# Attention with gated experts: the keys cut into tiles of 128, 128 and 105 in place of three overlapping tiles of 121

**Trace summary.** One profiled execution on the slowest core, in us unless ns is written; L12 is line 12 of the kernel. 1 busy time (PEld: TensorE's weight loads), 2 busy tenths in 40 slices (PEclk: granted clock), 3 DMA queues, 4 the chain that ended last, 5 costly groups with the idle time before them and its releaser, 6 DMA issues.

```text
span 867.2 us, 24659 instructions
## 1 busy us (share of the span) xinstructions
PE 809.1 (93%) x8306; PEld 654.3 (75%) x8306; DVE 559.2 (64%) x1348; ACT 527.4 (61%) x1185; POOL 401.5 (46%) x451
## 2 busy tenths in 40 slices
PE   2689799999999999999999999998898999999997
PEld 2567577777777777777777787765697989989986
DVE  2366366576667666766676667666658678686775
ACT  3246366566666666766676666656465666666654
POOL 5444344445444544554555454501354454554643
PEclk9789799899999999999999999998799999999999
DMA  3998976677768886778687778750001101011000
GB/s 104 183 182 234 176 162 139 132 168 169 174 137 174 167 173 135 177 160 179 133 184 168 164 147 176 159 106 11 25 12 30 45 1 50 1 48 48 0 25 24
DMA packets 93617, 101.48 MB, mean 117 GB/s; under 512 B 35384, under 2 KB 86912, under 8 KB 90496
## 3 DMA queue, kind: packets, MB, share of 16 engines
q1 hardware_dynamic: 93572, 100.89, 53.3%
HBM read 71.39 MB, written 29.21 MB: 116 GB/s over the span
## 4 chain that ended last, share of the span: by engine, by line
PE 74%; DVE 13%; DMA 4%; SPq 3%; issue 3%; POOL 2%; ACT 0%; DVEq 0%; POOLq 0%
PE psum L943 14%; PE psum L956 11%; PE psum L880 10%; PE psum L1069 7%; PE psum L932 7%; PE psum L897 7%; PE psum L1055 7%; PE psum L984 3%; PE psum L914 3%; DVE negmax L681 3%; DVE probs L837 2%; DMA qs<-mrow 2%; PE psum L966 2%; PE psum L1042 1%; DVE xn L792 1%
## 5 line engine op out<-in xcount | busy, mean ns | idle before, releaser
L681 DVE TENSOR_REDUCE negmax<-psum 100x1 f32<-100x361 f32 x512 | 266.1, 531 | 175.2 <-PE psum L880 172.1
L532 ACT ACTIVATE probs<-psum 121x400 f32<-121x400 f32 x384 | 188.0, 505 | 97.2 <-PE psum L943 96.6
L880 PE MATMUL psum<-ks,qs 96*100 96x361 bf16 x512 | 163.1, 329 | 12.4 <-DMA qs<-qscr 9.1
L943 PE MATMUL psum<-qs,ks 98*121 98x100 bf16 x1536 | 160.8, 228 | 6.0 <-DMA qs<-mrow 4.5
L943 PEld LDWEIGHTS psum<-qs,ks 98*121 98x121 bf16 x1536 | 123.1, 137 | 55.0 <-issue 45.7
L488 POOL TENSOR_TENSOR sq_lo<-sq,sq_hi 128x512 fp32r<-128x512 f32 (+2 forms) x84 | 98.7, 1176 | 109.3 <-ACT sq_hi L632 109.3
L956 PE MATMUL psum<-probs,vs 120*32 120x100 f32 (+1 forms) x3072 | 141.0, 263 | 0.5 <-ACT probs L532 0.5
L837 DVE SCALAR_TENSOR_TENSOR probs<-psum,cw,probs 128x256 f32<-128x256 f32 x200 | 83.4, 476 | 56.0 <-PE psum L1069 55.3
L956 PEld LDWEIGHTS psum<-probs,vs 120*32 120x32 f32 (+1 forms) x3072 | 61.6, 109 | 60.2 <-issue 32.9
L438 POOL TENSOR_TENSOR ctx_lo<-ctx_raw,ctx_hi 128x722 fp32r<-128x722 f32 x31 | 49.6, 1601 | 122.9 <-ACT ctx_hi L515 122.9
L1069 PE MATMUL psum<-down_hi,sq_hi 128*128 128x256 f32 x300 | 85.9, 286 | 6.2 <-DVE probs L837 2.9
(11 more groups left out here) (128 smaller groups left out, 1703.5 us busy)
## 6 DMA issues: line engine op xcount, KB each, us to landing
kscr<-kp SPq DMA_DIRECT2D x32, 541.5 KB, 6.6
ks<-kscr SPq DMA_DIRECT2D x32, 541.5 KB, 6.6
ctx_raw<-in_ctx_t SPq DMA_DIRECT2D x32, 361.0 KB, 3.2
ks<-kscr SPq DMA_DIRECT2D x32, 361.0 KB, 7.6
qs<-qscr SPq DMA_DIRECT2D x192, 50.0 KB, 7.1
ks<-kscr SPq DMA_DIRECT2D x32, 180.5 KB, 8.6
qscr<-qp SPq DMA_DIRECT2D x32, 150.0 KB, 5.9
xl<-in_x SPq DMA_DIRECT2D x32, 100.0 KB
```

Source lines behind the costliest of these rows:

```text
L532: nc.scalar.activation(probs[0:KT, i], psum[0:KT, SCORE_BANK[i % 2], 0:HPU * SQ], ACT.Exp, scale=SCALE).then_inc(exp_ready, 1)
L681: nc.vector.tensor_reduce(negmax[:, h:h + 1], psum[0:SQ, ROW_BANK[h % 2], 0:SK], axis=AX_X, op=ALU.max, negate=True).then_inc(max_ready, 1)
L880: mm(psum[0:SQ, ROW_BANK[h % 2], 0:SK], qs[0:ROWS, b.buf, h], ks[b.buf][0:ROWS, h], start=True, stop=True).then_inc(row_mm, 1)
L943: ins = mm(psum[0:KT, SCORE_BANK[u % 2], j * SQ:(j + 1) * SQ], ks[b.buf][0:MROWS, h, t * KSTEP:t * KSTEP + KT], qs[0:MROWS, b.buf, h], sta ...
```

**Starting point.**

- time, median of 3 runs: 871.36 us (870.89 to 871.81)
- span of the profiled execution: 867.2 us
- TensorE matmul (PE) busy: 809.1 us, 93%
- TensorE weight load (PEld) busy: 654.3 us, 75%
- VectorE (DVE) busy: 559.2 us, 64%
- ScalarE (ACT) busy: 527.4 us, 61%
- GpSimd (POOL) busy: 401.5 us, 46%
- share of the chain that ended last: `scores` L943 / `times_v` L956 / `row_scores` L880: 14% / 11% / 10%

**Computes.**

```python
Q = (layernorm(x) @ Wq + bq).reshape(B, Sq, H, D).transpose(0, 2, 1, 3)   # B 32, Sq 100, H 16, D 16
K = (ctx @ Wk + bk).reshape(B, Sk, H, D).transpose(0, 2, 1, 3)            # Sk 361
V = (ctx @ Wv + bv).reshape(B, Sk, H, D).transpose(0, 2, 1, 3)
scores = jnp.einsum('bhqd,bhkd->bhqk', Q, K) / jnp.sqrt(jnp.float32(D))
attn = jax.nn.softmax(scores, axis=-1)
out = jnp.einsum('bhqk,bhkd->bhqd', attn, V)
x = x + tanh(g_xattn) * (out @ Wo + bo)
x = x + tanh(g_ffn) * experts(layernorm(x))
```

**Modification.** The tiles no longer overlap: keys 0 to 127, 128 to 255 and 256 to 360. The value projection, its copy and the product with V use 128, 128 and 105 keys. The score matmuls load 128 columns in all three tiles; in the third, the last 23 columns are the first keys of the next head, and behind the last head 23 columns of zeros that the key buffers get at the start. For this, a key buffer becomes one flat row of 16 x 361 + 23 elements. The score matmul then writes 128 rows in PSUM, and the exponential works on 128 partitions.

```diff
-KT = 121
-KSTEP = 120
+KT = 128
+KLAST = SK - 2 * KT
+KPAD = 3 * KT - SK
+def keys(t):
+    return KT if t < NT - 1 else KLAST
...
-            ks_buf = {i: sb1(f"ks{i}", [128, H, SK], BF16) for i in (2, 0, 1)}
+            ks_buf = {i: sb1(f"ks{i}", [128, H * SK + KPAD], BF16) for i in (2, 0, 1)}
...
-                        sp.dma_start(ks[bv.buf][lo * D:(lo + n) * D], kv[0:n * D].rearrange("p (h k) -> p h k", h=H)).then_inc(ks_in[bv.buf], 16)
+                        sp.dma_start(ks[bv.buf][lo * D:(lo + n) * D, 0:H * SK], kv[0:n * D]).then_inc(ks_in[bv.buf], 16)
...
-                        nc.scalar.activation(vs[0:KT, bv.buf, t, :, 0:D],
-                                             psum[0:KT, (D2, D1, D2)[t], 0:E].rearrange("p (h d) -> p h d", h=H),
+                        nc.scalar.activation(vs[0:keys(t), bv.buf, t, :, 0:D],
+                                             psum[0:keys(t), (D2, D1, D2)[t], 0:E].rearrange("p (h d) -> p h d", h=H),
...
+            for i in range(3):
+                nc.vector.memset(ks[i][0:ROWS, H * SK:], 0.0)
...
-                mm(psum[0:SQ, ROW_BANK[h % 2], 0:SK], qs[0:ROWS, b.buf, h], ks[b.buf][0:ROWS, h],
+                mm(psum[0:SQ, ROW_BANK[h % 2], 0:SK], qs[0:ROWS, b.buf, h], ks[b.buf][0:ROWS, h * SK:(h + 1) * SK],
...
-                parts = [(v[:, b.buf, c, t * KSTEP:t * KSTEP + KT], w[:, c]) for c in range(CI)
+                parts = [(v[:, b.buf, c, t * KT:t * KT + keys(t)], w[:, c]) for c in range(CI)
...
-                    ins = mm(psum[0:KT, (D2, D1, D2)[t], 0:E], v, w, start=(i == 0), stop=(i == len(parts) - 1))
+                    ins = mm(psum[0:keys(t), (D2, D1, D2)[t], 0:E], v, w, start=(i == 0), stop=(i == len(parts) - 1))
...
-                    ins = mm(psum[0:KT, SCORE_BANK[u % 2], j * SQ:(j + 1) * SQ], ks[b.buf][0:MROWS, h, t * KSTEP:t * KSTEP + KT],
+                    ins = mm(psum[0:KT, SCORE_BANK[u % 2], j * SQ:(j + 1) * SQ], ks[b.buf][0:MROWS, h * SK + t * KT:h * SK + (t + 1) * KT],
...
-                n = KT if t == NT - 1 else KSTEP
+                n = keys(t)
```

**Estimate beforehand.** TensorE was taken to bound attention: at most 18 us from the score matmuls' pitch, some 4 us more from first loads, part lost to late exponentials, so 18 us off, giving 853 us, between 842 and 876.5.

**After the run.** Change in run time: -2.6%.

| | before | changed |
|---|---|---|
| time, median | 871.12 us (4 runs, 867.77 to 871.81) | 847.55 us (4 runs, 841.82 to 853.86) |
| ratio to before | | 0.9741, 95% interval 0.9687 to 0.9795 |
| span of the profiled execution | 867.2 us | 845.0 us |
| PE busy / PEld busy | 809.1 / 654.3 us | 782.7 / 625.9 us |
| first and last start of the score matmuls | 58.1 and 613.4 us | 59.7 and 590.9 us |

A forecast was written before the change was run, and what follows sets the result against it.

The forecast's parts named there:

- TensorE bounds attention and goes on doing so: Attention, 260 to 460 us: TensorE is the limit, busy 198.41 of 200 us; ScalarE and VectorE only 133 and 134 us.
- The score matmuls wait for their loads: Score matmuls in attention: 65 ns each, where 100 moving columns need about 53 ns, so the weight loads set the pace.
- A load of full width is short, held likelier at 0.62: Score weight loads: all 128 two-byte columns take a shorter path than fewer columns; chance 0.62.
- A score matmul every 65 ns, which would fall by at most 12 ns to 53, 18 us in all: The 1536 score matmuls: their pitch falls to the moving side, saving at most 12 ns each, 18 us.
- 4 us more for the first load of a unit: First score load of each unit, open behind 0.15 us of idle: may give some 10 ns x 384, 4 us.
- Some 4 us lost where exponentials come late: Attention: part of the gain is lost where exponentials arrive late, so only 18 us are taken off.
- The other side, 876 us without a short path: Score loads: no short path, 7 more columns cost 3 ns x 1536, 4.5 us, ending at 876 us; slower given 0.28.

The follow-up runs named there:

- second trace of the changed kernel: The changed kernel unaltered, run again beside the follow-up kernels on one chip: 846.72 us, against 870.47 us for the kernel before.

**Why the prediction was right, and which terms were mis-sized.**

The main cause of the measured outcome is the weight load of the score matmuls. With 121 columns its record took 137 ns and with all 128 it takes 98 ns. This is shown from both sides: the changed kernel with 127 columns a tile took 870.09 us, as long as the kernel before (870.47 us beside it), and the kernel before with its overlapping tiles kept and that load made 128 columns wide (the key buffer flat, as this needs) took 846.67 us, as long as the changed kernel (846.72 us). That the tiles no longer overlap is worth nothing that these runs can show.

853 us were forecast and 847.55 us measured. The mechanism was right. Of the terms of the sum, one was too large, one too small, and a loss that was reckoned with did not come; these errors offset each other, so that the time is this near is partly luck.

- **TensorE bounds attention and goes on doing so: right.** It is busy 198 of 200 us before and after, and matmuls come 4% faster. ScalarE and VectorE had room, and took the faster pace.
- **The score matmuls wait for their loads: right.** Four of them took 0.26 us before and take 0.195 us now, with the same 100 moving columns.
- **A load of full width is short, held likelier at 0.62: it was so,** though no row of the kernel before could show it. The 4-byte loads of 128 columns, the nearest rows there, pointed the other way: they show no relief (190 ns at 128 columns, 183 at 121), and still show none (190 at 128, 170 at 105). The Trainium skill, page "TensorE: Matmul & The Clock Gate", section "Weight-path perf modes", states that loads of exactly 128 columns that are not FP32 are made fast automatically; the trace agrees, with 139 ns at 127 columns against 98 ns at 128, and 192 ns for a 4-byte load of 128.
- **A score matmul every 65 ns, which would fall by at most 12 ns to 53, 18 us in all: mis-sized.** 65 ns was an average over four unequal distances. In a unit behind a product with V they were 93, 56, 57 and 56 ns and are 55, 48, 43 and 47 ns. Apart from the first, a distance fell by 6 to 14 ns, down to values under the 53 ns that were taken for the floor; together that is some 11 us, an estimate from these distances, of which one or two are given back in longer distances ahead of a unit. The floor was too high because it added the 11 ns that two 256-column matmuls in a row show over their moving time; 43 to 48 ns are only 1 to 6 ns over the 42 ns of 100 columns.
- **4 us more for the first load of a unit, which nothing hides: too little.** Behind a product with V (nine units of twelve, 288 in all) the distance from the first score matmul to the second fell by 38 ns, which is 11 us. In the other units this distance is 48 ns before and now.
- **Some 4 us lost where exponentials come late: this did not happen.** TensorE waited 0.4 us in all for exponentials ahead of scores, before and after. What grew most among its waits is the one for the row of maxima ahead of the scores, from 4.5 to 7.2 us; in the second trace of the changed kernel it is 3.4 us, so it is no effect of the change that these traces show.
- **The sum.** 18 us were forecast. The steady steps give 0.64 us x 32 = 20.6 us, and the medians differ by 23.6 us. In one trace of the kernel before and one of the changed kernel, about 1 us of the other 3 lies in the one step, from 87 us on, in which TensorE also waits and the granted clock falls. This step took 27.1 us in the kernel before and 27.3 with 127 columns, and 24.4 to 25.4 us in four traces of kernels whose score loads were of full width in all units or in two of three: at least 1.7 us less, where a steady step gives 0.64. Why it gives more than a steady step is not shown. The other 2 us lie where the granted clock was 0.83 (160 to 180 us) in the trace before and 1.00 in the first of the changed kernel. In a second trace of the changed kernel it was 0.83 again, so they say nothing of the change, and what the medians hold beyond the steps stays open.
- **The other side, 876 us without a short path,** stayed in the stated range of 842 to 876.5 us, which so covered the case of no gain as well. It is what the kernel with 127 columns comes near to, but at 870.09 us: its step is 0.10 us longer than before, about 3 us in all, and the time does not show even that.

**What to carry to other kernels.**

Where a two-byte operand is loaded as weights for a short moving side (here 100 columns) and TensorE is the limit, load exactly 128 columns even if some are not wanted: seven unread columns a load made 24 us here, and one column too few gave it all back. Look first whether the moving side hides the load, by the distance between single starts in the timeline and not by an average over a group: here more than half of the gain of a unit lay behind its first matmul. The 125 ns loads of the plain scores start while another matmul is in the array, ahead of 361 moving columns; a shorter one would probably be worth little there, but no run here tests it. Padding costs only room behind the last row if the columns past the end of one row are the start of the next; what reads the result must skip the extra rows, as the product with V does here, with its 105 keys.

**What the runs showed of the hardware.**

- The records of two-byte loads follow the columns up to 127 (means from 300 to 500 us, at a granted clock of 1.00: 100 columns 125 ns, 105 columns 128 ns, 121 columns 135 ns, 127 columns 137 ns), and 128 columns take 99 ns. What a load itself takes shows where two follow each other behind a product with V: the second starts behind the first by 46 ns at 105 columns, 52 ns at 121, 55 ns at 127, and 15 ns at 128 (medians). One column in each cycle of 2.4 GHz would be 44, 50, 53 and 53 ns. The Trainium skill, page "TensorE: Matmul & The Clock Gate", section "Weight-path perf modes", gives about 2 times as measured on trn2 and 4 times in theory for fp8; from 55 to 15 ns these two-byte loads come to 3.7 times, and the measurement decides.
- Where four score matmuls with 100 moving columns follow each other, the distance from the third to the fourth is 50 ns with loads of 105 columns, 57 ns with 121 and 59 ns with 127, each about 6 ns over the columns of the load at 2.4 GHz. With loads of 128 columns it is 43 ns, 1 ns over the 42 ns of the moving columns.
- The short load needs neither all 128 rows (the loads have 98) nor an even start. Each head's keys start 361 elements behind those of the head before, so every other head starts at an odd two-byte element; still, the longest of all 1536 records is 148 ns and the median 98.
- The exponential of 400 elements takes 505 ns on 121 and on 128 partitions.
- Two executions of one kernel can differ in the granted clock of a stretch: from 160 to 180 us it was 1.00 in one trace of the changed kernel and 0.83 in the other.
